# GpSimd's third V product of a cross-attention tile, issued behind the second pair of gathers instead of the first

**Trace summary.** How to read it: one execution, slowest core, us unless ns; L and a number is a source line. 1 busy time by engine, 2 the same in 40 slices (tenths; PEclk the granted TensorE clock), 3 DMA queues, 4 the chain that set the end, 5 groups by cost and what they waited for, 6 DMA issues and landing times.

```text
span 2330.3 us, 34401 instructions
## 1 busy us (share of the span) xinstructions
PE 1991.3 (85%) x11744; PEld 1041.8 (45%) x11744; DVE 1784.3 (77%) x2384; ACT 1060.5 (46%) x1854; POOL 1225.5 (53%) x1116
## 2 busy tenths in 40 slices
PE   5798989999999989873238888989889999888997
PEld 2343434444434434321115555555555555555555
DVE  7677878787888888652778988888888888888850
ACT  3354555555555646552123444444444444444444
POOL 3255756666665747553536546546455455455420
PEclk9899999999999999985669999999999999999999
DMA  5443434444443534321956566666576566675520
GB/s 191 136 123 119 126 107 131 138 136 146 128 154 109 159 118 126 102 96 45 370 213 220 190 232 221 203 227 220 194 246 215 196 240 198 209 253 197 203 86 19
DMA packets 188808, 392.50 MB, mean 168 GB/s; under 512 B 20692, under 2 KB 82260, under 8 KB 188632
## 3 DMA queue, kind: packets, MB, share of 16 engines
q1 hardware_dynamic: 133336, 188.91, 25.4%
q0 software_dynamic: 55296, 201.35, 25.1%
HBM read 312.33 MB, written 77.59 MB: 167 GB/s over the span
## 4 chain that ended last, share of the span: by engine, by line
DVE 29%; DMA 11%; issue 5%; POOL 4%; PE 3%; SPq 1%; ACT 0%; DVEq 0%; ACTq 0%; POOLq 0%
DMA nb<-kv_flat,idx_rows 9%; DVE bank L1568 8%; DVE logits L1515 6%; DVE nb L1506 5%; DVE nb L1564 4%; POOL nb L1639 4%; PE bank L1243 1%; DMA own<-kv_flat 1%; PE bank L1219 1%; DVE bank L1574 1%; DVE logits L1519 1%; DVE own L1510 1%; DVE top L1537 1%; DVE total L1545 1%; SPq L1138 1%
## 5 line engine op out<-in xcount | busy, mean ns | idle before, releaser
L1639 POOL DMA_INDIRECT nb<-kv_flat,idx_rows x384 | 366.9, 956 | 137.6 <-issue 90.6
L762 DVE TENSOR_REDUCE neg_max<-rows_ps 128x1 f32<-128x512 f32 x512 | 328.2, 684 | 109.9 <-PE rows_ps L532 105.9
L1506 DVE TENSOR_TENSOR nb<-nb,bank 128x1024 f32<-128x1024 f32 x192 | 231.5, 1218 | 140.8 <-DMA nb<-kv_flat,idx_rows 122.7
L677 ACT ACTIVATE probsT<-e_ps 128x1024 f32<-128x1024 f32 x256 | 261.5, 1021 | 106.1 <-PE e_ps L564 89.1
L1667 POOL TENSOR_TENSOR nb<-nb,weights 128x1024 f32<-128x1024 f32 x96 | 182.6, 1914 | 241.6 <-DVE weights L1552 240.9
L1568 DVE TENSOR_TENSOR bank<-bank,nb 128x512 f32<-128x512 f32 x384 | 268.3, 699 | 25.1 <-DVE bank L1568 0.9
L1219 PE MATMUL bank<-x2T_lo,w_hi_sb 128*128 128x256 f16 x1024 | 282.4, 276 | 2.9 <-issue 2.9
L1219 PE MATMUL bank<-x2T_hi,w_hi_sb 128*128 128x256 f16 x1024 | 282.6, 276 | 1.5 <-issue 1.5
L1219 PE MATMUL bank<-x2T_hi,w_lo_sb 128*128 128x256 f16 x1024 | 282.0, 275 | 0.5 <-issue 0.4
L1515 DVE TENSOR_REDUCE logits<-nb 128x32 f32<-128x1024 f32 x192 | 230.0, 1212 | 0.0
L1422 ACT ACTIVATE hid_hi<-bank,b_down 128x256 f16<-128x256 f32 x256 | 120.6, 471 | 240.5 <-remote 121.5
(11 more groups left out here) (164 smaller groups left out, 3922.6 us busy)
## 6 DMA issues: line engine op xcount, KB each, us to landing
kv_flat<-kv_nat SPq DMA_DIRECT2D x128, 256.0 KB, 3.1
own<-kv_flat SPq DMA_DIRECT2D x32, 512.0 KB
q_stack<-qk_dram SPq DMA_DIRECT2D x96, 128.0 KB, 2.7
k_stack<-qk_dram SPq DMA_DIRECT2D x96, 128.0 KB, 3.1
piece<-in_pieces SPq DMA_DIRECT2D x40, 256.0 KB, 3.0
in_sb<-in_xT SPq DMA_DIRECT2D x8, 1024.0 KB, 6.0
in_sb<-in_ctxT SPq DMA_DIRECT2D x8, 1024.0 KB, 8.3
qk_dram<-hi SPq DMA_DIRECT2D x32, 256.0 KB, 2.5
```

The source lines that it names most:

```text
L677: act.activation(probsT[:, PROBS_PLACE[quad % 2][kt], side:side + 2, :], e_ps[:], ACT.Exp, scale=1.0 / (Q_UP * K_UP)).then_inc(e_done, 1)
L762: dve.tensor_reduce(neg_max[:, g % 2, at + i:at + i + 1], rows_ps[:, i, :], AX.X, ALU.max, negate=True).then_inc(max_done, 1)
L1506: dve.tensor_tensor(kk, kk, q.unsqueeze(1).to_broadcast([P, GN, D]), ALU.mult)\
L1639: pool.indirect_dma_start(nb[:, slot(lt, g), k, :], None, kv_flat, bass.IndirectOffsetOnAxis(idx_rows[:, lt, at:at + 1], 0))\
```

**Timings so far.**

| what | value |
|---|---|
| median of 3 runs | 2336.17 us (2333.2 to 2337.91) |
| profiled execution, its own time | 2332.11 us |
| span of the profiled execution | 2330.3 us |
| PE (matmul) busy | 1991.3 us, 85% of the span |
| VectorE busy | 1784.3 us, 77% |
| GpSimd busy | 1225.5 us, 53% |
| ScalarE busy | 1060.5 us, 46% |
| gathers (line 1639) | 384, mean 956 ns of GpSimd each |
| V products on GpSimd (line 1667) | 96, mean 1914 ns each |
| chain that ended last, by engine | VectorE 29%, DMA 11%, issue 5%, GpSimd 4%, PE 3% |

**Reference program.**

```python
# flatK, flatV: keys and values of the context, then those of the tree's levels (means of keys, sums of values)
nk = flatK[:, :, idx_table]                                   # 12 nodes for each position
nv = flatV[:, :, idx_table]
self_logits = jnp.einsum('bhnd,bhnd->bhn', Q, K) * scale
nbr_logits = jnp.einsum('bhld,bhlnd->bhln', Q, nk) * scale
nbr_logits = jnp.where(causal_mask[None, None], -jnp.inf, nbr_logits)
all_logits = jnp.concatenate([self_logits[..., None], nbr_logits], axis=-1)
w = jax.nn.softmax(all_logits, axis=-1)
all_v = jnp.concatenate([V[:, :, :, None, :], nv], axis=3)
out = jnp.einsum('bhln,bhlnd->bhld', w, all_v)
```

**Modification.** GpSimd still issues the same six pairs of gathers behind the first two V products of a tile and still does the same third V product (group 5). That product stands behind the second of the six pairs (`k == 1`) and no longer behind the first.

```diff
                         for k, i in enumerate(range((lt + 1) * NG + AHEAD, (lt + 2) * NG + AHEAD)):
                             if more or i < TT * NG:
                                 gather(b, i)
-                            if k == 0:
+                            if k == 1:
                                 weight_values(b, lt, POOL_V_GROUPS[-1:])
```

**After the run.** New time over old: 0.9957, so close to no change.

| what | before | after |
|---|---|---|
| median of 19 runs each | 2336.17 us (2325.83 to 2341.52) | 2325.96 us (2320.54 to 2334.66) |
| ratio to before, 95% interval | | 0.9957 (0.9946 to 0.9968) |
| profiled execution, its own time | 2332.11 us | 2320.54 us |
| span of the profiled execution | 2330.3 us | 2318.7 us |
| chain that ended last | VectorE 29%, DMA 11%, issue 5%, GpSimd 4%, PE 3% | VectorE 25%, PE 9%, DMA 8%, GpSimd 5%, issue 5% |

The change makes the kernel 0.43% faster, 10.2 us by the medians. In a second timing, where the kernel before took 2338.31 us, the changed kernel took 2324.11 us, a ratio of 0.9936 (0.9915 to 0.9958).

What follows compares the result with a forecast made beforehand. The prediction took VectorE's waits for gathered rows, 122.7 us in 75 waits, to bound the cross-attention stage. A gain of about 0.35 us for each of 31 tiles, 11 us, gave 2325 us, range 2311 to 2341.

Steps and rivals of the forecast that it cites:

- The gathers behind the second pair: GpSimd's issue in cross-attention: pairs three to six are issued when they were; group 5's last gather at 1731.46 us either way.
- The long wait for the second pair's rows: VectorE's 2.78 us wait in cross-attention shrinks by about 1.9 us, as the second pair starts about 1.9 us earlier.
- The keys of group 5 set the end: VectorE in cross-attention: group 5's keys set a tile's end; 0.3 to 0.7 us of the last gather pair's delay goes.
- The last two sums wait 0.3 to 0.5 us for the product: VectorE's last two sums of a tile, beginning near 1727.2 us, wait 0.3 to 0.5 us for the later product.
- This wait costs nothing: The sums' 0.3 to 0.5 us wait costs nothing on the chain, because VectorE idles for the gathers behind them anyway.
- Less is queued ahead of group 5's gathers: Gather queue: with the second pair moved forward, less is queued ahead of the last pair; 0.3 to 0.7 us goes.
- The sum, 0.35 us a tile: Total forecast gain in cross-attention: about 0.35 us for each of 31 tiles, 11 us.
- The way to the other side: Later product delays sums, TensorE's projection and freed slots by about 0.5 us a tile, unabsorbed: about 2351 us; slower: 0.18.

**Why the prediction was right.**

The measured 2325.96 us lies 1 us from the predicted 2325 us.

The main cause: with GpSimd's 1.9 us product out of the way, the second pair of gathers starts 1.8 us earlier in every tile (third gather at 8.35 us behind the weights instead of 10.15 us), the DMA engines have moved the rows of the first eight gathers some 0.3 us sooner (0.38 and 0.26 us in two pairs of traces), and VectorE waits less for gathered rows and queries ahead of the next tile's keys, 111.1 us in all where it was 139.5 us. That is worth more than the 21.0 us that it now waits for the moved product. The period of a tile fell from 35.12 to 34.74 us, which over 31 tiles is 11.8 us; the medians differ by 10.2 us, and by 14.2 us in a second timing.

Where the product stands decides how soon the bytes are through. Each line is one or two traces, the first two columns are means of 28 tiles behind the weights (the first from the records of the DMA packets), and the last is the time from the first tile's weights to the last tile's:

| us | bytes of eight gathers moved | keys of group 5 start | first tile to last |
|---|---|---|---|
| behind the first pair, as before (two traces) | 22.13, 22.03 | 23.50, 23.38 | 1092.9, 1098.4 |
| behind the second pair, the change (two traces) | 21.75, 21.77 | 22.96, 23.09 | 1081.3, 1086.2 |
| between the two gathers of the second pair | 21.90 | 23.37 | 1089.4 |
| behind the third pair | 21.47 | 22.71 | 1114.6 |
| ahead of all six pairs | 22.00 | 23.39 | 1290.8 |

Step by step, each said first as it was forecast:

- The gathers behind the second pair are issued when they were. Right: the eighth starts at 16.40 us in both.
- The long wait for the second pair's rows shrinks by about 1.9 us. It shrank by a little less: from the start of group 2's keys to that of group 3's it is 3.95 us before and 2.28 us after, 1.67 us less. None of that alone is a gain, since group 2's keys start 0.35 us later and VectorE waits again for the next rows.
- The keys of group 5 set the end and start 0.3 to 0.7 us earlier. Right: 0.54 us, and 0.29 us between two traces taken on one chip (23.38 to 23.09 us).
- The last two sums wait 0.3 to 0.5 us for the product. A bit too small: they start 0.60 us later (11.91 to 12.51 us).
- This wait costs nothing. Nearly, but not shown to be nothing: with the wait taken away alone, 16.1 of its 21.0 us were absorbed (20.7 us came back as other waits ahead of the keys, and 4.6 us of waits for TensorE's query went), the keys of group 5 started at the same 22.96 us, the period fell by 0.11 us more, and the kernel took 0.9929 (0.9904 to 0.9953) of the time before, against 0.9957 (0.9946 to 0.9968) and 0.9936 (0.9915 to 0.9958) for the change. A full price would have been 0.8% more.
- Less is queued ahead of group 5's gathers. Borne out by the bytes: at 22 us behind the weights the gathers have moved 4.28 MB where it was 4.15 MB, and the 0.13 MB between them are 0.36 us at the 370 GB/s of that stretch. With the product ahead of all gathers the eighth gather was issued 0.8 us earlier and the first 1.1 us later, and the bytes of eight gathers were through when they were before: the stream of rows since the first gather sets the landing, not the last issue alone.
- The sum, 0.35 us a tile. Right in size (0.38 us), and that it hits the time to 1 us is in part luck: 0.35 us was taken near the lower end of 0.3 to 0.7 us without a stated reason. The keys of group 5 moved by 0.54 us, and 0.16 us were lost again behind them, which the sum did not have. Two traces of one kernel differ by up to 0.18 us of period, and the second timing came out 14.2 us lower, not 11.

The Trainium skill, on the page "DMA: Bandwidth & Descriptors", section "Anatomy of one DMA — SWDGE (gpsimd) path", puts one DMA issued by GpSimd at about 2.0 us plus its bytes at 436 GB/s; by that page a gather of 512 KB takes an estimated 3.2 us when it is alone. By the trace before, the eighth gather's issue began at 1731.46 us and the keys that need it started at 1738.39 us, 6.9 us later, more than twice the estimate. Rows that stand in a queue fit this: from 16 to 22 us behind the weights the DMA engines are busy all the time (98% and more in the mean of 28 tiles). They are not all of it: a tile's first two gathers have no others ahead of them, and their bytes were through at 12.33 us, 5.2 us behind the start of the second one's issue (7.10 us).

Two stretches of the changed kernel, in the tile whose weights are ready at 1709.98 us; the last two columns are the DMA engines' busy share and GB/s:

```profile
1725.00:1728.00 3.00, 3.00 (x11) 1.27 (x10) 2.35 (x2) 0.60 (x1) 2.39 (x3) 0.57 0.87 227
1728.00:1731.00 3.00, 3.00 (x21) 1.77 (x19) 1.27 (x2) 1.15 (x3) 2.15 (x3) 1.00 1.01 384
```

The rate drops to 227 GB/s some 5 us behind GpSimd's gap in issuing (1720.25 to 1722.33 us) and is full again behind it. The mean of 28 tiles shows the same for the gathers alone. Before the change, with the gap from 8 to 10 us behind the weights, they move 240 GB/s from 12 to 16 us and 355 GB/s from 16 to 18 us; after it, with the gap from 10.5 to 12.5 us, 315 and 263 GB/s. The later gap costs fewer bytes.

The way to the other side, that the later product holds up the sums and TensorE behind them, was real, one place further on. With the product behind the third pair the sums came 3.1 us later than before, TensorE's wait for their output grew from 89.7 to 133.4 us, VectorE waited 41.2 us for queries that TensorE made too late, and the kernel was slower than before, 1.0057 (1.0036 to 1.0078).

**What to carry to other kernels.**

An in-order engine that both issues transfers and computes makes a gap in the stream of transfers each time it computes; put the work where enough is already queued to cover the gap, not where the stream has just begun. Before a result is moved later, follow every engine that needs it, not only the next one. VectorE's own waits, 3.5 to 4.4 us a tile, would have covered both delays; 0.60 us was mostly free, and 3.1 us was not, because TensorE needs the sums too and then makes VectorE's next query late. And average the starts over many equal tiles: the effect was 0.4 us, which one tile did not show. Where only one stage is changed, time that stage in the trace: the stretch ahead of it differed by up to 8 us between these traces.

**What the runs showed of the hardware.**

- A signal that GpSimd raises in program order behind a gather does not say that the gather has been issued. One placed behind the second pair rose 8.77 us behind the weights, while that pair's issues ran from 10.15 us to near 12.4 us, and the sums that waited for it were not delayed (11.94 us against 11.91 us).
- A matmul's signal can come 10 us behind the end that the profile shows for it. With the product ahead of all gathers ScalarE's instruction at 1745.15 us waits for a signal of TensorE's line 1226, whose record ends at about 1735.1 us (such ends are modelled). The trace's semaphore record has that signal at 1745.13 us; the median for this line is 0.01 us behind the recorded end.

```profile
1745.15 0.47 ACT L1457 ACTIVATE hid_lo<-bank,b_sb 128x256 f16<-128x256 f32 x1 [11.28 <-remote]
```

```profile
1734.83 0.27 PE L1226 MATMUL bank<-hid_hi,minus_up 128*128 128x256 f16 x1
```

- ScalarE's waits of this kind ("remote") go with long unbroken rows of gathers. They came to 272.7 us with all twelve gathers of a tile in one row (product ahead of all), 161.9 and 182.5 us with ten (product behind the first pair), 142.0 us with nine (between), 68.8, 97.8 and 115.1 us with eight (the change twice, and without the wait), and 41.3 us with six (behind the third pair). In the case above the signal rose 3.4 us behind the start of the row's last issue (1741.75 us). No run isolated the cause. In the kernels before and after the change these waits hardly reach VectorE, which waited for TensorE's query 2.8 and 4.6 us in all.
